# Weighting and turning the message rows on GpSimd, storing the sums from ScalarE, and storing the zero rows one stage later

### Which function is being tuned?

```python
def _L0_gnn_ref(nfeat, efeat, src, dst, etype, relation_weight, res_w1, res_w2):
    h = nfeat
    h_proj = jnp.einsum('nd,rde->rne', h, relation_weight)
    t_r = h_proj[etype, src]
    h_r = h_proj[etype, dst]
    att = jnp.sum(t_r * jnp.tanh(h_r + efeat), axis=-1)
    seg_max = jax.lax.stop_gradient(jax.ops.segment_max(att, dst, num_segments=N))
    att_exp = jnp.exp(att - seg_max[dst])
    denom = jax.ops.segment_sum(att_exp, dst, num_segments=N)
    a = att_exp / denom[dst]
    msg = h[src] * a[:, None]
    h_nb = jax.ops.segment_sum(msg, dst, num_segments=N)
    out = jax.nn.leaky_relu((h + h_nb) @ res_w1.T, NEG_SLOPE) + jax.nn.leaky_relu(h * h_nb @ res_w2.T, NEG_SLOPE)
    return out
```

### What was edited?

In weighted sums the order of work changes, and not what is computed. GpSimd takes both the multiplication by the weights and the turn to channel-major order, in one operation per chunk that reads `rows` with the channel as the outer index and writes `msg` in order. VectorE keeps the carry and the scans. ScalarE keeps the flags and the copy back to edge-major order, and now issues the stores of the sums itself. The flags of a chunk are made two chunks ahead. The 16 stores of zero rows leave this stage: ScalarE issues 8 of them in each of the two following stages, from a buffer that VectorE clears there. In the first of the two ScalarE waits until they have landed before the stage ends; in the second SyncE waits for them in the stage's last block, beside the layer norm.

The new lines, with the lines that they replace left out (they are in the kernel above):

```diff
--- before.py
+++ after.py
@@ -1235,102 +1235,119 @@
 def weighted_sums(nc, g):
 
     with phase(nc) as s:
...
+        rows = s.sb("rows", [P, 2, K, D])
+        msg, total = s.sb("msg", [P, 2, D, K]), s.sb("sums", [P, 2, D, K])
+        run, cs = s.sb("run", [P, 2, K, D]), s.sb("cs", [P, 2, 1])
         flags = s.ps("flags_w", [P, 2, 512])
...
+        got, stored = ([s.sem(f"{n}{k}") for k in range(2)] for n in ("got", "stored"))
+        dve_c, weighed, flagged, scanned, ready = (s.sem(n) for n in ("dve_c", "weighed", "flagged", "scanned", "ready"))
         with nc.Block() as block:
             @block.sync
             def _(sp):
                 with sp.Fori(0, NCH // 2) as i:
                     for k in range(2):
...
+                        sp.wait_ge(weighed, i * 2 + k + 1)
                         sp.dma_start(rows[:, k].rearrange("p j c -> p (j c)"),
                                      g.x_src[0:EP, :].rearrange("(p j) c -> p (j c)", p=P)[:, bass.ds((i * 2 + k) * (K * D), K * D)]
                                      ).then_inc(got[k], 16)
 
+            @block.gpsimd
+            def _(pool):
+                pool.sem_inc(weighed, 2)
+                for x in range(NCH):
+                    i, k = divmod(x, 2)
+                    pool.wait_ge(got[k], i * 16 + 16)
+                    pool.wait_ge(scanned, x + 1)
+                    pool.tensor_tensor(msg[:, k], rows[:, k].rearrange("p j c -> p c j"),
+                                       g.score[:, 0, x * K:(x + 1) * K].unsqueeze(1).to_broadcast([P, D, K]), ALU.mult).then_inc(weighed, 1)
+
             @block.vector
             def _(v):
                 c = Chain(v, dve_c)
...
+                v.sem_inc(scanned, 2)
+                c.link(v.memset(total[:, 1, :, K - 1], 0.0))
 
                 def scan(i, k):
...
+                    x = i * 2 + k
+                    c.link(v.tensor_copy(cs[:, k, :], g.cont[:, bass.ds(x * K, 1)]))
+                    v.wait_ge(weighed, x + 3)
+                    c.link(v.scalar_tensor_tensor(msg[:, k, :, 0], total[:, 1 - k, :, K - 1], cs[:, k, :], msg[:, k, :, 0],
                                                   ALU.mult, ALU.add))
...
+                    v.wait_ge(flagged, x + 1)
+                    v.wait_ge(ready, x + 1)
                     flat = lambda t: t[:, k].rearrange("p c j -> p (c j)")
                     for n in range(0, D * K, FP * K):
                         last = v.tensor_tensor_scan(flat(total)[:, n:n + FP * K], flags[:, k, 0:FP * K], flat(msg)[:, n:n + FP * K],
                                                     0.0, ALU.mult, ALU.add)
                     c.link(last)
...
+                    v.sem_inc(scanned, 1)
+
                 before = c.n
                 with v.Fori(0, NCH // 2 - 1) as i:
...
+                    c.begin(i, 6)
+                    c.turn = i * 6 + before
                     c.n = 0
...
+                    for k in range(2):
+                        scan(i, k)
                     c.n += before
                 c.end(NCH // 2 - 1)
...
+                for k in range(2):
+                    scan(NCH // 2 - 1, k)
+                c.link(v.tensor_copy(g.tail[:, :], total[:, 1, :, K - 1]))
 
             @block.scalar
             def _(act):
...
+                act.sem_inc(ready, 2)
+                for k in range(2):
+                    act.sem_inc(stored[k], 16)
+
+                def flag(x, k):
                     act.activation(flags[:, k, 0:FP * K].rearrange("p (c j) -> p c j", j=K),
...
+                                   g.contz[:, bass.ds(x * K, K)].unsqueeze(1).to_broadcast([P, FP, K]), ACT.Copy).then_inc(flagged, 1)
 
                 def turn(i, last):
...
+                    for k in range(2):
+                        x = i * 2 + k
+                        act.wait_ge(scanned, x + 3)
+                        if not last:
+                            flag(x + 2, k)
+                        act.wait_ge(stored[k], i * 16 + 16)
+                        act.activation(run[:, k], total[:, k].rearrange("p c j -> p j c"), ACT.Copy).then_inc(ready, 1)
+                        act.wait_ge(ready, x + 3)
+                        act.dma_start(g.scanned[0:EP, :].rearrange("(p j) c -> p (j c)", p=P)[:, bass.ds(x * (K * D), K * D)],
+                                      run[:, k].rearrange("p j c -> p (j c)")).then_inc(stored[k], 16)
+
+                for k in range(2):
+                    flag(k, k)
                 with act.Fori(0, NCH // 2 - 1) as i:
                     turn(i, False)
                 turn(NCH // 2 - 1, True)
...
+                for k in range(2):
+                    act.wait_ge(stored[k], (NCH // 2 + 1) * 16)
+
+
+class StartRows:
+
+
+    PARTS = 16
+
+    def __init__(self, g, s, lo, hi):
+        self.g, self.lo, self.hi = g, lo, hi
+        self.zero = s.sb("zero_rows", [P, (EP + NR) * D // P // self.PARTS])
+        self.zeroed, self.zeros = s.sem("zeroed"), s.sem("zeros_stored")
+
+    def clear(self, v):
+        v.memset(self.zero[:, :], 0.0).then_inc(self.zeroed, 1)
+
+    def store(self, eng):
+        z = self.zero.shape[1]
+        eng.wait_ge(self.zeroed, 1)
+        for n in range(self.lo, self.hi):
+            eng.dma_start(self.g.start_rows.rearrange("(p j) c -> p (j c)", p=P)[:, n * z:(n + 1) * z],
+                          self.zero[:, :]).then_inc(self.zeros, 16)
+
+    def landed(self, eng):
+        eng.wait_ge(self.zeros, 16 * (self.hi - self.lo))
 
 
 class NodeSums:
@@ -1367,7 +1384,13 @@
 
     with phase(nc) as s:
         sums, beside = NodeSums(nc, g, s, out), StepJoins(g, s, joins, dinv2)
+        starts = StartRows(g, s, 0, StartRows.PARTS // 2)
         with nc.Block() as block:
+            @block.scalar
+            def _(act):
+                starts.store(act)
+                starts.landed(act)
+
             @block.sync
             def _(sp):
                 sums.keep(sp)
@@ -1382,6 +1405,7 @@
 
             @block.vector
             def _(v):
+                starts.clear(v)
                 beside.vector(v)
                 sums.add(v)
 
@@ -1493,7 +1517,12 @@
         stat = s.sb("stat", [P, 3, NB])
         ps = s.ps("psw", [D, 2, D])
         loaded, turned, chain, var_ready, std_ready = (s.sem(n) for n in ("loaded", "wturned", "chain", "var", "std"))
+        starts = StartRows(g, s, StartRows.PARTS // 2, StartRows.PARTS)
         with nc.Block() as block:
+            @block.scalar
+            def _(act):
+                starts.store(act)
+
             @block.sync
             def _(sp):
                 sp.dma_start(wr[:, 0, :], a["rw1"]).then_inc(loaded, 16)
@@ -1509,12 +1538,17 @@
             @block.vector
             def _(v):
                 c = Chain(v, chain)
+                starts.clear(v)
                 c.mark(v.tensor_tensor(ab[:, 0], g.x[:, :, :], nbh[:, :, :], ALU.add))
                 c.mark(v.tensor_tensor(ab[:, 1], g.x[:, :, :], nbh[:, :, :], ALU.mult))
                 v.wait_ge(turned, 1)
                 c.link(v.tensor_copy(wT[:, :, :], ps[:, :, :]))
         node_linear(nc, g, [ab[:, 0], ab[:, 1]], [wT[:, 0, :], wT[:, 1, :]], z)
         with nc.Block() as block:
+            @block.sync
+            def _(sp):
+                starts.landed(sp)
+
             @block.vector
             def _(v):
                 c = Chain(v, chain)
```

More of the change, by code:

```diff
@@ L1237, in weighted_sums @@
     with phase(nc) as s:
-        rows, ws = s.sb("rows", [P, 2, K, D]), s.sb("ws", [P, 2, K])
-        sums = Sums(g, s, [s.pool_sem(g, k) for k in range(2)])
+        rows = s.sb("rows", [P, 2, K, D])
+        msg, total = s.sb("msg", [P, 2, D, K]), s.sb("sums", [P, 2, D, K])
+        run, cs = s.sb("run", [P, 2, K, D]), s.sb("cs", [P, 2, 1])
         flags = s.ps("flags_w", [P, 2, 512])
-        got = [s.sem(f"got{k}") for k in range(2)]
-        dve_c, weighted, relaid, firsts = s.sem("dve_c"), s.sem("weighted"), s.sem("relaid"), s.sem("firsts")
-        zero, zeroed, zeros = s.sb("zero_rows", [P, (EP + NR) * D // P // 16]), s.sem("zeroed"), s.sem("zeros_stored")
+        got, stored = ([s.sem(f"{n}{k}") for k in range(2)] for n in ("got", "stored"))
+        dve_c, weighed, flagged, scanned, ready = (s.sem(n) for n in ("dve_c", "weighed", "flagged", "scanned", "ready"))
         with nc.Block() as block:
@@ L1248, in _ @@
                     for k in range(2):
-                        sp.wait_ge(relaid, i * 2 + k + 1)
+                        sp.wait_ge(weighed, i * 2 + k + 1)
                         sp.dma_start(rows[:, k].rearrange("p j c -> p (j c)"),
@@ L1256, in _ @@
                 c = Chain(v, dve_c)
[L1257 to L1263, removed]
+                v.sem_inc(scanned, 2)
+                c.link(v.memset(total[:, 1, :, K - 1], 0.0))
                 def scan(i, k):
[L1266 to L1269, removed]
+                    x = i * 2 + k
+                    c.link(v.tensor_copy(cs[:, k, :], g.cont[:, bass.ds(x * K, 1)]))
+                    v.wait_ge(weighed, x + 3)
```

(25 more changed lines are left out.)

### Where does the old version spend its time?

How to read it: one execution, slowest core, us unless ns; L and a number is a source line. 1 busy time by engine, 2 the same in 40 slices (tenths; PEclk the granted TensorE clock), 3 DMA queues, 4 the chain that set the end, 5 groups by cost and what they waited for, 6 DMA issues and landing times. The chain is left out here.

```text
span 6913.8 us, 104225 instructions
## 1 busy us (share of the span) xinstructions
PE 4165.2 (60%) x26738; PEld 3394.4 (49%) x26809; DVE 4752.3 (69%) x7323; ACT 2376.1 (34%) x3653; POOL 3765.7 (54%) x4265
## 2 busy tenths in 40 slices
PE   5888888110059846666643555554697555555596
PEld 2788887110048846656541323322595332333596
DVE  4777777786721126777755998887675998887674
ACT  5555565115612216666642121221222121221221
POOL 3677776000210027777763777774554777775453
PEclk9555555555569978888876877676897876776796
DMA  8798899987448853343425777776664777776662
GB/s 323 236 268 258 258 273 265 245 212 297 163 109 300 273 190 122 122 143 118 147 78 93 198 200 200 202 202 153 126 141 107 196 201 201 201 200 167 121 143 56
DMA packets 1473976, 1297.99 MB, mean 188 GB/s; under 512 B 1259081, under 2 KB 1298655, under 8 KB 1460926
## 3 DMA queue, kind: packets, MB, share of 16 engines
q1 hardware_dynamic: 901946, 663.37, 32.1%
q0 software_dynamic: 168608, 443.33, 24.8%
q10 hardware_dynamic: 403300, 189.91, 9.8%
HBM read 943.87 MB, written 351.34 MB: 187 GB/s over the span
## 5 line engine op out<-in xcount | busy, mean ns | idle before, releaser
L2402 POOL DMA_INDIRECT rows_p<-node_rows,stage_i x1632 | 1543.4, 946 | 642.8 <-issue 630.3
L2456 PE MATMUL psZ<-parts_r,hot_t 128*128 x4896 | 1120.6, 400 | 817.6 <-DVE lz L2537 806.3
L2456 PEld LDWEIGHTS psZ<-parts_r,hot_t 128*128 128x128 bf16 x4896 | 594.6, 121 | 1349.3 <-issue 1015.5
L731 POOL DMA_INDIRECT rows_s<-hpx,hpST x784 | 739.8, 944 | 263.6 <-issue 239.7
L1860 POOL DMA_INDIRECT both<-table,srcI x784 | 739.8, 944 | 244.5 <-issue 238.3
L2545 DVE TENSOR_TENSOR psZ<-psZ,rows_p 128x1320 f32<-128x1320 f32 x408 | 625.9, 1534 | 203.5 <-DMA rows_p<-node_rows,stage_i 171.9
L749 PE MATMUL psP<-window,pair_hot 128*128 x3136 | 684.8, 409 | 101.4 <-DVE pair_run L828 65.8
L749 PEld LDWEIGHTS psP<-window,pair_hot 128*128 128x128 f32 x3136 | 660.7, 320 | 120.3 <-issue 119.8
L2493 ACT ACTIVATE near<-locs,node_lane 128x1536 bf16<-128x1536 uint8 x136 | 214.2, 1575 | 1461.7 <-DMA locs<-loc_rows 1461.6
L2852 PE MATMUL ps_steps<-A,xs 128*65 128x125 f32 x5184 | 577.5, 272 | 140.5 <-DVE A L2870 93.8
L2537 DVE SCALAR_TENSOR_TENSOR lz<-psZ,att 128x1320 f32<-128x1320 f32 (+2 forms) x428 | 642.2, 1501 | 8.4
(11 more groups left out here) (535 smaller groups left out, 7345.3 us busy)
## 6 DMA issues: line engine op xcount, KB each, us to landing
tile<-adj SPq DMA_DIRECT2D x168, 781.2 KB, 5.1
xs<-x_src SPq DMA_DIRECT2D x432, 128.0 KB, 3.1
x_src<-rows_p SPq DMA_DIRECT2D x204, 256.0 KB, 4.0
hpx<-stage ACTq DMA_DIRECT2D x25, 2048.0 KB, 7.0
window<-hpx SPq DMA_DIRECT2D x196, 256.0 KB
dst_runs<-pair_run SPq DMA_DIRECT2D x28, 1792.0 KB
eaT<-in_ea SPq DMA_DIRECT2D x28, 1792.0 KB, 7.0
adj<-tile SPq DMA_DIRECT2D x42, 781.2 KB
```

The source lines that it names most:

```text
L731: pool.indirect_dma_start(rows[:, k, j, :], None, g.hpx, bass.IndirectOffsetOnAxis(g.hpST[:, x * K + j:x * K + j + 1], 0)).then_inc(got[k] ...
L2402: pool.indirect_dma_start(rows[:, k, j, :], None, g.node_rows, bass.IndirectOffsetOnAxis(stage[:, k, j:j + 1], 0)).then_inc(got[k], 16)
L2456: last = pe.matmul(psZ[:, n % 2, j, 0:ZH], hot[:, k, col * CE:(col + 1) * CE], parts[:, bass.ds(at[col], 1), q, :].rearrange("p o c -> p ( ...
```

### How long did it take before?

| what | value |
|---|---|
| time, median of 3 runs | 6919.93 us (6913.48 to 6923.39) |
| the profiled execution's own time | 6915.71 us |
| its span | 6913.8 us |
| weighted sums: first load issued, last store issued | 1585.1 us, 1840.4 us |
| sums and joins: first and last operation | 1852.2 us, 1938.9 us |
| busy in the whole span | DVE 69%, POOL 54%, ACT 34%, PE 60% |

### What was predicted before the run?

The prediction took ScalarE as full in steady weighted sums (58.0 of 60 us). Earlier start and shorter period gain 82 us, 13 us are given back in the next two stages: net 69, so 6851 us, between 6818 and 6890.

### Faster or slower?

Run time stayed within half a per cent, up by 0.34%.

The changed kernel takes 6940.58 us (median; 6936.79 to 6949.16) beside 6919.93 us before: a ratio of 1.0034, with a 95% interval of 1.0024 to 1.0044. It is slower by 21 us, where 69 us less was forecast. The interval leaves out 1, so the change is a small loss and not noise. The profiled execution has a span of 6940.2 us.

A forecast was written before the change was run, and what follows sets the result against it.

The forecast's parts named there:

- VectorE keeps 0.34 + 4.03 us and waits: Steady chunks of weighted sums: VectorE's carry (0.34 us), four scans (4.03 us) and waits come to near 4.9 us per chunk.
- slow case: GpSimd's 256-byte-stride operation takes over 9.5 us, contending with VectorE for SBUF: period 9.9 us, time 6965 us; slower had 0.06.
- The GpSimd operation: GpSimd's new operation per chunk of weighted sums, 1792 elements: at least 4.1 us, 7.0 if strided reads cost more, taken as 5.5.
- The period of 5.7 us: Weighted sums: scans 5.7 us apart instead of about 7.7, so the last scan starts at 1750 us instead of 1832.
- The zero rows at the stage's start: Start of weighted sums: without zero stores holding ScalarE's queue 31.8 us, the first carry starts near 1596 us instead of 1623.2.
- The price in the next stage: Stage after weighted sums: 13.2 MB of zeros beside the gathers, whose end already waits for transfers, cost about 8 us.
- The price in the stage behind it: Second stage after weighted sums: a memset before the first addition and eight ScalarE issues before the barrier, about 5 us together.

### Why was the prediction wrong?

**The main cause.** The change was forecast to save 69 us and costs 21 (6940.6 us beside 6919.9). The changed kernel is slower because VectorE's small carry operation, which brings the last 64 sums of one chunk per partition into the next and reads two tensors from SBUF, is held until GpSimd's new operation ends, and the semaphores start the two at nearly the same moment in every chunk but the last. The carry's mean over the 28 chunks went from 0.34 to 4.43 us, and the scans wait for it: 4.88 us of GpSimd and 4.03 us of scans follow each other instead of running side by side, and a chunk takes 9.45 us where it took about 7.4.

Three variants of the changed kernel show it. With the carry's first input read from PSUM (and a small copy that puts it there) the kernel took 6835.3 us; with GpSimd's start moved behind the carry, and no operand changed, 6835.0 us. With the carry from PSUM but the scans' flags moved to SBUF the wait moved to the first scan of a chunk, and the kernel took 6922.4 us, in one run. The kernel before takes 6908.9 us on the chip of these three, so that their ratios to it are 0.989, 0.989 and 1.002, where the changed kernel has 1.0034. The stage weighted sums takes 278.4 us in the changed kernel and 172.3, 171.2 and 266.2 in the three. In the changed kernel and all three variants the GpSimd operation takes 4.88 to 4.90 us.

The Trainium skill, "SBUF — State Buffer", section "Who interferes with whom", states this rule: a VectorE instruction with two SBUF inputs contends with a GpSimd instruction that reads SBUF, and one with at most one SBUF input (outside of certain modes) does not. It also says "Issue order, not op shape, decides who blocks". The traces agree as far as they reach: the carry with two tensors in SBUF is held 4.1 us, with one it takes 0.33 us in the middle of GpSimd's operation, and the scans, with their flags in PSUM, stay at 1.07 us each beside it. GpSimd began first in every chunk in which VectorE was held; the other order did not come up in these chunks and is not shown.

**"VectorE keeps 0.34 + 4.03 us and waits": the step that failed.** The sum took the carry's duration from a kernel in which GpSimd computed nothing in the chunks. What the carry reads and who runs beside it was not asked, so the term of 0.34 us measured 4.43, and GpSimd's operation and the scans, which the sum let overlap, did not. The prediction named contention only in its slow case, as a GpSimd operation of over 9.5 us, and there it came to a period (the time from one chunk to the next) of 9.9 us, with 9.45 measured. That nearness is luck: it was VectorE that was held, and GpSimd's operation stayed at 4.88 us.

**The GpSimd operation, forecast at 5.5 us with bounds of 4.1 and 7.0.** It takes 4.88 us, or 2.7 ns for each of 1792 elements, with the turn in it. The width of this term was taken for the main doubt, and it was not the doubt.

**The period of 5.7 us.** With the meeting taken away it is 5.4 to 5.7 us with the carry from PSUM, and 5.48 us with GpSimd behind the carry. Those kernels run 1.1% faster than the kernel before (ratio 0.989, 0.9874 to 0.9907), which is about 76 us; 69 us had been forecast for a sum without contention. In the stage itself they gain 92 and 93 us, where 82 had been forecast.

**The zero rows at the stage's start: right.** The first carry was forecast to start 11 us behind the first load. It started 9.4 us behind it, where it had started 38.1 us behind it before; it was then held itself and was done at 14.4 us. With the zero rows alone moved, weighted sums became 39.8 us shorter.

**The price in the next stage, forecast at 8 us: none seen.** The zeros were to collide with the gathers at the end of the stage. They do not meet: the 13.2 MB had moved in about the stage's first 42 us (363 GB/s from 1860 to 1900 us, 22 GB/s in the 40 us behind), and at its end the DMA share is as it was (0.90 from 1910 to 1940 us, 0.89 from 1901.8 to 1931.8 in the trace before, which is the same part of the stage). The stage took 93.5 us with the zeros in it and 94.0 without. The length follows GpSimd's issues of the gathers: the last addition starts 11.4 us behind the last issue in both traces. One thing does reach these issues. Where VectorE's new memset of 2.75 us begins with the first of them, that issue takes 3.70 us, against 1.03 before; in the trace before, a later issue took 7.6 us instead, and the 25 issues of the sums add up to 35.1 us before and 34.2 after. In the other four traces with the zeros in the stage it took 93.6, 93.8, 94.0 and once 98.9 us; in that trace a single issue took 9.5 us. Why single issues take so long was not tested, so a price of some us hidden by this is not ruled out.

**The price in the stage behind it, forecast at 5 us: 8 us.** The eight issues take ScalarE 8.3 us, after a memset of 2.75 us, and the linear layer begins behind a barrier that waits for them. TensorE's first transposes wait 9.3 us there.

### What carries over to other kernels?

Before work is moved to GpSimd, list what VectorE does at the same time and count the tensors that each of its operations reads from SBUF. Here those with two, a carry of 64 elements and a scan of 448, were held until a GpSimd operation that had begun before them ended, however small they were; those with one were not. Where the held operation is short and on the path, either give it one input from PSUM or start GpSimd just behind it: here each took 106 to 107 us out of the stage, the second with one semaphore and no other edit. A small operation whose duration comes near that of another engine's operation, and which ends with it, is the sign of it in a timeline; by the groups alone it passes for a busy engine, since the time held is counted as busy.

### What did the runs show of the hardware?

- A 64-element carry with two tensors in SBUF takes 0.34 us alone and 4.70 us when it starts 0.3 us behind a 4.88 us GpSimd operation; 0.14 us lie between the two ends. A one-input copy in the same place takes 0.15 us as always. With one tensor in PSUM, and the other and the factor `cs` of one value per partition in SBUF, the carry takes 0.33 us beside GpSimd.
- A scan whose flags moved from PSUM to SBUF was held in the same way: 4.36 us instead of 1.07.
- GpSimd's product of 128x1792 f32, read at a stride of 256 bytes and written in order, takes 4.88 us; 320 elements read in order within a head take 0.73 us.
- GpSimd's issue of an indirect gather that began together with VectorE's memset of 128x3236 f32 (2.75 us) took 3.69 or 3.70 us in the changed kernel and in the four kernels of the experiments; without the memset the same issue took 1.03 us.
- Of eight stores of 1.6 MB issued one behind another, the first two hold ScalarE 0.34 and 0.46 us, where a single 0.9 MB store of the sums holds it 0.34 us, and the later ones about 1.3 us each; the eight take 8.3 to 9.0 us. With the transfers of weighted sums beside them, sixteen took 31.8 us.
